# Two weight loads placed behind the stacking transfers, and ten pieces of their product behind the first batch's scores

## The chip, the cores and the metric

One core of one Trainium2 chip runs the kernel. The metric is the device time of the program in microseconds (us), lower being better. The kernel before was run three times: 132.32, 134.62 and 135.81 us, median 134.62 us.

## The reference

One layer of a perceiver-like model on x of 2 batches x 256 rows x 256 features, float32 throughout:

- a layer norm of x, then a causal cross attention with 16 heads of 16 features over the first 256 rows of a context, with an output projection and biases, added to x;
- a layer norm, then a causal attention without heads: q, k and v are each 1024 wide (`w_q`, `w_k`, `w_v`: 1024 x 256), scores q·k / 32, softmax, and `w_o` back to 256 features, added to x;
- a layer norm, then a gated feed-forward network with weights rounded to three values and activations rounded to 8 bits, added to x.

```python
sm = jnp.einsum('nlhd,nshd->nlhs', q, k) / math.sqrt(D)      # first attention, 16 heads
...
q = jnp.einsum('oi,bsi->bso', w_q, in_features)              # second attention
k = jnp.einsum('oi,bsi->bso', w_k, in_features)
scores = jnp.einsum('bqd,bkd->bqk', q, k) / jnp.sqrt(...)
```

## The kernel before, in words

Everything is one program with an order written out by hand for each engine; semaphores join the engines, and an engine that waits holds all that stands behind it in its own order.

**The first weight product.** The second attention's scores need only the 256 x 256 product of `w_q` and `w_k`, so the kernel computes that product once. `wqk(pieces)` (L617) calls `square` (L608): 16 pieces, of which each is one 128-row slice of the long dimension for one half of the output, in PSUM bank 6. A piece is one call and two matmul instructions in the trace (float32, 128x256). The result is copied out by ScalarE (L512) for the second attention, much later.

**The stacking.** The first attention's scores are computed in bfloat16 at more than bfloat16's accuracy: q and k are each split into three bfloat16 parts a, b and c (`split_k`, `split_q`, VectorE), and 96 rows of parts are stacked under each other, so that one matmul over 96 rows sums the products that matter. The parts get to their rows by DMA: `stack_k` and `stack_q` (L290 to L306) issue, for each batch, 6 transfers of k and 6 of q, 128 KB each, SBUF to SBUF, in runs of 256 bfloat16 values. They are shared out to three queues, SyncE (SP), ScalarE (ACT) and GpSimd (POOL), by `K_QUEUE` and `Q_QUEUE`; SP has 7 for either batch. `stacked(b)` (L645) makes TensorE wait for all transfers of batch b.

**The first batch's scores.** `l1(b, units)` (L623) computes a unit of scores: the mask by a matmul (L636), then the heads' scores (L640), 1024 columns in two banks. VectorE takes the row maxima of each unit (`maxima`, L1061), six units for a batch, and a unit may start only when the one two before it has been reduced. After six units VectorE writes `shift`, TensorE turns it (`shift_turn`, L651), ScalarE copies it out, and SP stacks it (`stack_shift`, L342) for the second pass over the scores (`l2`, L663).

**SP's queue.** SP loads x, bqk, wq, wv and then the two weights of the product, `wsq` and `wsk` (1 MB each, contiguous 8 KB a partition). Then it issues its stacking transfers for both batches, then the weights of the other product, `wsv` and `wso` (the same size and shape), then it waits for the shift of batch 0, and then come `wo` and the three feed-forward weights.

**TensorE's order.** Around the change it is: projections of k, q and v; four pieces of the product; wait for batch 0's stack; six units of scores of batch 0, each followed by one piece (pieces 4 to 9); wait for batch 1's stack; unit 0 of batch 1; piece 10; `shift_turn(0)`; the other units of batch 1 with pieces 11 to 15 and the first `l2` units between.

Of the kernel before, what the change touches and what calls it, by code (L numbers as in the profile page):

```python
# [24 lines left out]
P = 128  # L25
# [38 lines left out]
def perceiver_layer(nc, x, ctx_t, wq_t, wk_t, wv_t, wo_t, bqk, bvo, w_q, w_k, w_v, wo2_t, wg_t, wu_t, wd_t, out):  # L64
    with ExitStack() as ctx:
# [3 lines left out]
        def sem(name):  # L69
            return ctx.enter_context(nc.semaphore(name))  # L70


        def view(region, at, shape, dt=F32):

            n = 1
            for d in shape:
                n *= d
            words = n // 2 if dt == BF16 else n
            flat = region[:, at:at + words]
            flat = flat.bitcast(dt) if dt != F32 else flat  # L80
            if len(shape) == 2:
                return flat.rearrange("p (a b) -> p a b", a=shape[0])
            if len(shape) == 3:
                return flat.rearrange("p (a b c) -> p a b c", a=shape[0], b=shape[1])
            return flat
# [16 lines left out]
        wsq_sb, wsk_sb = (view(wqk_region, i * JT * D, [JT, D]) for i in range(2))  # L102
# [87 lines left out]
        def bank(i, n=512):  # L190
            return ps[:, i, 0:n]

        def banks(i, n):
# [3 lines left out]
        ld = {n: sem("ld_" + n) for n in ("x", "ctx", "wk", "wq", "wv", "wo", "bqk", "bvo",  # L197
                                          "wsq", "wsk", "wsv", "wso", "wg", "wu", "wd")}
# [91 lines left out]
        def stack_k(eng, who, b):  # L290

            at = slice(b * L, (b + 1) * L)
            for s in K_QUEUE[b][who]:
                c = K_SLOTS[s]
                eng.wait_ge({"a": k_evac, "b": kb_done, "c": kc_done}[c], KT)
                eng.dma_start(k_stack[16 * s:16 * s + 16, :, at], k_part[c][:, :, at]).then_inc(k_dma[who][b], 16)  # L296

        def stack_q(eng, who, b):
            at = slice(b * L, (b + 1) * L)
            for s in Q_QUEUE[b][who]:  # L300
                c = Q_SLOTS[s]
                if c == "a":
                    eng.wait_ge(q_evac, KT * (b + 1))
                else:
                    eng.wait_ge(qb_done if c == "b" else qc_done, b + 1)
                eng.dma_start(q_stack[16 * s:16 * s + 16, :, at], q_part[c][:, b]).then_inc(q_dma[who][b], 16)  # L306
# [13 lines left out]
        def l1_slot(n):  # L320
            return 2 * (n % 2)
# [3 lines left out]
        @block.sync  # L325
        def _(sp):
            def load(name, dst, src):
                sp.dma_start(dst, src).then_inc(ld[name], 16)

            load("x", x_sb[:], x.rearrange("b (t p) d -> p (b t) d", p=P))  # L330
            load("bqk", bqk_sb[:], bqk.rearrange("p (a m) -> p a m", a=2))
            load("wq", wq_sb[:], wq_t.rearrange("(k p) n -> p k n", p=P))
            load("wv", wv_sb[:], wv_t.rearrange("(k p) n -> p k n", p=P))
            load("wsq", wsq_sb[:], w_q.rearrange("(p k) n -> p k n", p=P))
            load("wsk", wsk_sb[:], w_k.rearrange("(p k) n -> p k n", p=P))
            for b in range(NB):
                stack_k(sp, "sp", b)
                stack_q(sp, "sp", b)
            load("wsv", wsv_sb[:], w_v.rearrange("(p k) n -> p k n", p=P))
            load("wso", wso_sb[:], wo2_t.rearrange("(p k) n -> p k n", p=P))  # L340

            def stack_shift(b):  # L342
                sp.wait_ge(sht_evac, b + 1)
                sp.dma_start(q_stack[SLOT_ROWS:STACK, :, b * L:(b + 1) * L], shift_t[:, b, :]).then_inc(shift_dma[b], 16)

            stack_shift(0)
            load("wo", wo_sb[:], wo_t.rearrange("(k p) n -> p k n", p=P))
            load("wg", wg_sb[:], wg_t.rearrange("(k p) n -> p k n", p=P))
            load("wu", wu_sb[:], wu_t.rearrange("(k p) n -> p k n", p=P))
            load("wd", wd_sb[:], wd_t.rearrange("(k p) n -> p k n", p=P))  # L350
            stack_shift(1)
            for r in range(NT):
                sp.wait_ge(o_done, r + 1)
                sp.dma_start(out[r // QT, (r % QT) * P:(r % QT + 1) * P, :], o_sb[:, r, :]).then_inc(o_dma, 16)
            sp.wait_ge(o_dma, 16 * NT)
# [196 lines left out]
        def _(pe):  # L552
# [55 lines left out]
            def square(dst, left, right, pieces, done):  # L608

                for i in pieces:  # L610
                    m, k = i // JT, i % JT
                    last = mm(dst[:, m * D:(m + 1) * D], left[:, k, m * P:(m + 1) * P], right[:, k, :],  # L612
                              start=(k == 0), stop=(k == JT - 1))
                    if i == KT * JT - 1:
                        last.then_inc(done, 1)

            def wqk(pieces):  # L617
                square(bank(6), wsq_sb, wsk_sb, pieces, a_done)
# [4 lines left out]
            def l1(b, units):  # L623

                for u in units:
                    qt, h0, nh, nk = L1_UNITS[u]
                    n = NL1 * b + u
                    s = l1_slot(n)
                    if n == 1:
                        pe.wait_ge(qb_done, NB)  # L630
                    if n >= 2:
                        pe.wait_ge(l1_drained, n - 1)
                    half = nh // 2
                    for j in range(2):
                        heads = bank(s + j).rearrange("p (h k) -> p h k", h=half)
                        mm(heads[:, :, nk - P:nk], ident16[:], mask16[:].unsqueeze(1).to_broadcast([P, half, P]),  # L636
                           start=True, stop=False, skip_group_check=True)
                        for i in range(half):
                            h = h0 + j * half + i
                            last = mm(heads[:, i, :], q_stack[0:SLOT_ROWS, h, b * L + qt * P:b * L + (qt + 1) * P],  # L640
                                      k_stack[0:SLOT_ROWS, h, b * L:b * L + nk], start=False, stop=(i == half - 1),
                                      skip_group_check=True)
                    last.then_inc(l1_done, 1)

            def stacked(b):  # L645
                for queue, dma in ((K_QUEUE[b], k_dma), (Q_QUEUE[b], q_dma)):
                    for who, slots in queue.items():
                        if slots:
                            pe.wait_ge(dma[who][b], 16 * len(slots))
# [183 lines left out]
                    last = mm(bank(GATE_BANK[r], D), hq_t[:, r, f, :], wt[:, f, :], start=(f == 0), stop=(f == FT - 1))  # L833
                last.then_inc(down_done, 1)

            pe.wait_ge(ld["wsq"], 16)
            pe.wait_ge(ld["wsk"], 16)
            pe.wait_ge(kb_done, KT)
            wqk(range(0, 4))
            pe.wait_ge(xt_evac, NB)  # L840
            stacked(0)
            for u in range(NL1):
                l1(0, [u])
                wqk([4 + u])
            stacked(1)
            l1(1, [0])
            wqk([10])
            shift_turn(0)
# [536 lines left out]
```

## Time and profile before

| | |
|---|---|
| runs of the kernel before | 132.32, 134.62, 135.81 us; median 134.62 us |
| the profiled execution | span of 133.5 us from its first to its last instruction; the page gives no other time for it |
| TensorE (PE) busy | 99.0 us, 74% of the span |
| VectorE (DVE) busy | 101.3 us, 76% |
| ScalarE (ACT), GpSimd (POOL) busy | 43.1 us, 49.0 us |
| DMA | 10206 packets, 13.53 MB, mean 101 GB/s |
| mean granted TensorE clock | 0.898 of full speed |

The profiled execution lies between the fastest and the median run: its span is 1.1 us under the median. Rows of the trace are given in microseconds from the span's start. The granted clock is 1.00 (2.4 GHz) or 0.50 (1.2 GHz); a figure between is a mean over a stretch. A DMA share over 1 means that packets' times overlap on an engine.

### The profile page before, as it was taken

What the parts mean: (1) busy time and instruction counts of PE and PEld (TensorE: products, weight loads), DVE (VectorE), ACT (ScalarE), POOL (GpSimd) and SP (SyncE); (2) the same over time, 40 slices, a digit from 0 to 9 for tenths busy, and PEclk for the clock granted to TensorE, in tenths of its full rate; (3) what the DMA queues carried; (4) which work ended last, traced back from release to release, by engine and by line L of the source; (5) the groups of instructions that cost most, each with busy time, mean ns of one, the idle gap of its engine ahead of it and who ended that gap; (6) DMA issues with size and microseconds to landing.
All of it is one profiled execution on the core that took longest, in us unless ns stands there. A gap on an engine that the chain in (4) does not pass through costs nothing.

```text
span 133.5 us, 1769 instructions
## 1 busy us (share of the span) xinstructions
PE 99.0 (74%) x640; PEld 69.8 (52%) x640; DVE 101.3 (76%) x232; ACT 43.1 (32%) x84; POOL 49.0 (37%) x51
## 2 busy tenths in 40 slices
PE   3989994004999999999993206789797886189992
PEld 3935882003675777558761006567676531035880
DVE  0399992000499999597999999997759899999892
ACT  2115310000000168566581001110521798053740
POOL 7900396000000037354789999500000007614300
PEclk9999999955599999999999655799999999856999
DMA  3999999999992099700000000000000000000004
GB/s 60 376 333 412 186 165 160 156 125 160 206 388 110 24 377 403 230 7 0 5 2 0 0 0 0 0 5 0 0 0 0 0 2 0 0 0 0 5 4 153
DMA packets 10206, 13.53 MB, mean 101 GB/s; under 512 B 822, under 2 KB 8598, under 8 KB 9686
## 3 DMA queue, kind: packets, MB, share of 16 engines
q1 hardware_dynamic: 8134, 11.06, 30.0%
q10 hardware_dynamic: 1776, 1.57, 5.8%
q0 software_dynamic: 288, 0.79, 3.8%
q8 instruction: 5, 0.08, 0.3%
q14 instruction: 3, 0.02, 0.1%
HBM read 9.70 MB, written 0.52 MB: 77 GB/s over the span
## 4 chain that ended last, share of the span: by engine, by line
DVE 42%; PE 37%; DMA 14%; issue 3%; ACT 2%; DVEq 0%
DMA q_region<-probs_region 10%; PE ps L612 7%; DVE vareps L994 6%; PE ps L562 6%; DVE tern L1292 5%; DVE xn L1008 5%; PE ps L796 4%; DMA in_region<-x 4%; DVE negmax L1061 3%; DVE rstd L1001 3%; PE ps L640 3%; PE ps L674 3%; DVE stats L965 3%; DVE wqk_x_region L1008 3%; PE ps L833 3%
## 5 line engine op out<-in xcount | busy, mean ns | idle before, releaser
L1061 DVE TENSOR_REDUCE negmax<-ps 128x4 f32<-128x1024 f32 (+1 forms) x12 | 14.1, 1220 | 14.9 <-PE ps L640 14.9
L386 POOL TENSOR_SCALAR_AFFINE_SELECT probs_region<-probs_region 128x256 f32<-128x256 f32 x16 | 8.4, 528 | 30.9 <-ACT probs_region L455 30.4
L636 PE MATMUL ps<-mask,ident 128*128 128x256 bf16 (+1 forms) x24 | 8.4, 349 | 10.3 <-DMA q_region<-probs_region 10.3
L399 POOL TENSOR_TENSOR probs_region<-wqk_region,probs_region 128x1024 f32<-128x1024 f32 x2 | 4.7, 2344 | 25.8 <-ACT wqk_region L447 25.7
L455 ACT ACTIVATE probs_region<-ps 128x512 f32<-128x512 f32 x16 | 9.1, 598 | 8.5 <-PE ps L674 8.4
L796 PE MATMUL ps<-tern,xq_t 128*128 128x512 bf16 x32 | 10.2, 460 | 1.5 <-ACT probs_region L496 1.0
L612 PE MATMUL ps<-wqk_region 128*128 128x256 f32 x32 | 10.2, 418 | 0.0
L994 DVE SCALAR_TENSOR_TENSOR vareps<-rstd,nhalf 128x1 f32<-128x1 f32 x36 | 9.7, 316 | 0.4
L640 PE MATMUL ps<-k_region,q_region 96*128 96x128 bf16 (+1 forms) x64 | 9.8, 269 | 0.0
L447 ACT ACTIVATE shift_t<-ps 48x256 bf16<-48x256 bf16 x2 | 0.7, 372 | 26.6 <-PE ps L562 26.6
L612 PE MATMUL ps<-wvo_region 128*128 128x256 f32 x32 | 9.1, 391 | 0.0
L562 PE MATMUL ps<-ident,xn 128*128 128x128 f32 x8 | 2.0, 360 | 9.4 <-DVE xn L1008 9.4
L636 PEld LDWEIGHTS ps<-mask,ident 128*128 128x128 bf16 x24 | 2.5, 106 | 12.0 <-issue 11.0
L674 PE MATMUL ps<-q_region,k_region 99*128 99x256 bf16 (+1 forms) x64 | 8.5, 247 | 0.1
L640 PEld LDWEIGHTS ps<-k_region,q_region 96*128 96x128 bf16 x64 | 6.4, 111 | 2.6 <-issue 1.6
L1008 DVE TENSOR_SCALAR xn<-xn_region,mv,rstd 128x256 f32<-128x256 f32 x4 | 7.1, 1817 | 0.1
L296 POOL DMA_DIRECT2D k_region<-probs_region x5 | 3.7, 886 | 8.7 <-DVE probs_region L1029 8.7
L796 PEld LDWEIGHTS ps<-tern,xq_t 128*128 128x128 bf16 x32 | 3.2, 112 | 7.0 <-issue 3.8
L674 PEld LDWEIGHTS ps<-q_region,k_region 99*128 99x128 bf16 x64 | 4.8, 99 | 3.4 <-ACT probs_region L455 1.0
L386 POOL TENSOR_SCALAR_AFFINE_SELECT wqk_region<-wqk_region 128x512 f32<-128x512 f32 x8 | 5.2, 650 | 3.7 <-ACT wqk_region L455 3.6
L559 PE MATMUL ps<-ones,ident 128*128 128x128 f32 x22 | 4.6, 398 | 2.3 <-POOL ident L369 2.3
L496 ACT ACTIVATE probs_region<-ps,gscale 128x512 f32<-128x512 f32 x8 | 5.2, 684 | 3.5 <-PE ps L796 3.3
(143 smaller groups left out, 245.6 us busy)
## 6 DMA issues: line engine op xcount, KB each, us to landing
wqk_region<-w_q SPq DMA_DIRECT2D x1, 1024.0 KB, 9.9
wqk_region<-w_k SPq DMA_DIRECT2D x1, 1024.0 KB, 13.4
wvo_region<-w_v SPq DMA_DIRECT2D x1, 1024.0 KB, 14.4
wvo_region<-wo_t SPq DMA_DIRECT2D x1, 1024.0 KB, 15.3
wg_sb<-wg_t SPq DMA_DIRECT2D x1, 1024.0 KB, 5.0
wu_sb<-wu_t SPq DMA_DIRECT2D x1, 1024.0 KB, 7.1
wd_sb<-wd_t SPq DMA_DIRECT2D x1, 1024.0 KB, 9.6
k_region<-probs_region SPq DMA_DIRECT2D x7, 128.0 KB, 6.3
```

Source lines behind the costliest of these rows:

```text
L386: pool.affine_select(out=diag, in_=diag, compare_op=ALU.is_ge, fill=0.0, base=0, pattern=[[0, unit[2]], [1, P]], channel_multiplier=-1).th ...
L455: act.activation(l2_probs(b, L2_UNITS[n]), l2_bank(b, n, L2_UNITS[n]), ACT.Exp, scale=X_SCALE)\
L562: return mm(dst, src, ident, start=True, stop=True, is_transpose=True)
L612: last = mm(dst[:, m * D:(m + 1) * D], left[:, k, m * P:(m + 1) * P], right[:, k, :], start=(k == 0), stop=(k == JT - 1))
L636: mm(heads[:, :, nk - P:nk], ident16[:], mask16[:].unsqueeze(1).to_broadcast([P, half, P]), start=True, stop=False, skip_group_check=True)
L640: last = mm(heads[:, i, :], q_stack[0:SLOT_ROWS, h, b * L + qt * P:b * L + (qt + 1) * P], k_stack[0:SLOT_ROWS, h, b * L:b * L + nk], start ...
L674: last = mm(dst[:, i, :], k_stack[0:STACK, h0 + i, b * L + kt * P:b * L + (kt + 1) * P], q_stack[0:STACK, h0 + i, b * L + kt * P:(b + 1) * ...
L796: last = mm(bank(first + j), xq_t[:, r, k, :], wt[:, k, j * 512:(j + 1) * 512], start=(k == 0), stop=(k == KT - 1))
L994: mark(dve.scalar_tensor_tensor(out=vareps[:, r:r + 1], in0=rstd[:, r:r + 1], scalar=nhalf[:, r:r + 1], in1=rstd[:, r:r + 1], op0=ALU.mult ...
L1008: dve.tensor_scalar(dst[:, r, :], src[:, r, :], mv[:, r, 0:1], rstd[:, r:r + 1], ALU.subtract, ALU.mult)\
L1061: dve.tensor_reduce(negmax[:, b, qt, h0:h0 + nh], banks(l1_slot(n), 2).rearrange("p (h k) -> p h k", h=nh), AX, ALU.max, negate=True).then ...
L1292: mark(dve.tensor_scalar(tern[i][:], ffn_w[i][:].rearrange("p a n -> p (a n)"), wthr[:, i:i + 1], None, ALU.is_le))
```

## The change

Two edits, and nothing else. On SP the loads of `wsq` and `wsk` move from before the stacking transfers to behind them. On TensorE the two waits for these loads move from before the first scores to behind the first batch's scores; of the product, pieces 0 to 3 no longer stand ahead of these scores and pieces 4 to 9 no longer between their units, but all ten stand in a row behind the wait for batch 1's stack and ahead of batch 1's first unit.

```diff
             load("wv", wv_sb[:], wv_t.rearrange("(k p) n -> p k n", p=P))
-            load("wsq", wsq_sb[:], w_q.rearrange("(p k) n -> p k n", p=P))
-            load("wsk", wsk_sb[:], w_k.rearrange("(p k) n -> p k n", p=P))
             for b in range(NB):
                 stack_k(sp, "sp", b)
                 stack_q(sp, "sp", b)
+            load("wsq", wsq_sb[:], w_q.rearrange("(p k) n -> p k n", p=P))
+            load("wsk", wsk_sb[:], w_k.rearrange("(p k) n -> p k n", p=P))
             load("wsv", wsv_sb[:], w_v.rearrange("(p k) n -> p k n", p=P))
             load("wso", wso_sb[:], wo2_t.rearrange("(p k) n -> p k n", p=P))
...
-            pe.wait_ge(ld["wsq"], 16)
-            pe.wait_ge(ld["wsk"], 16)
             pe.wait_ge(kb_done, KT)
-            wqk(range(0, 4))
             pe.wait_ge(xt_evac, NB)
             stacked(0)
             for u in range(NL1):
                 l1(0, [u])
-                wqk([4 + u])
+            pe.wait_ge(ld["wsq"], 16)
+            pe.wait_ge(ld["wsk"], 16)
             stacked(1)
+            wqk(range(0, 10))
             l1(1, [0])
             wqk([10])
             shift_turn(0)
```

## Rows read from the trace of the kernel before

**Rows 1.** The chain that ended last: start us, length us, what.

```profile
17.59 14.01 DMA q_region<-probs_region
31.60 0.24 issue
36.37 0.85 PE ps L612 x2
37.92 4.63 DVE negmax L1061 x4
43.48 0.29 PE ps L562 x2
60.40 0.63 PE ps L562 x4
92.17 1.31 PE ps L612 x6
```

**Rows 2.** Timeline of TensorE: start us, us, engine, line, operation, shapes, count [idle before].

```profile
19.63 1.89 PE L612 MATMUL ps<-wqk_region 128*128 128x256 f32 x8
31.84 0.59 PE L636 MATMUL ps<-mask,ident 128*128 128x512 bf16 x1 [10.32 <-DMA q_region<-probs_region]
41.56 0.38 PE L636 MATMUL ps<-mask,ident 128*128 128x512 bf16 x1
42.44 0.65 PE L612 MATMUL ps<-wqk_region 128*128 128x256 f32 x2
```

**Rows 3.** Timeline of VectorE, the maxima of both batches.

```profile
33.74 1.23 DVE L1061 TENSOR_REDUCE negmax<-ps 128x8 f32<-128x1024 f32 x1 [12.92 <-PE ps L640]
36.41 1.22 DVE L1061 TENSOR_REDUCE negmax<-ps 128x8 f32<-128x1024 f32 x1 [1.44 <-PE ps L640]
44.80 5.92 DVE L1061 TENSOR_REDUCE negmax<-ps 128x8 f32<-128x1024 f32 x5 [0.24 <-PE ps L640]
```

**Rows 4.** Stretches: us, busy us of each engine (count), TensorE clock, DMA share, GB/s.

```profile
9.50:11.80 2.30, 2.11 (x8) 0.80 (x6) 2.19 (x11) 1.28 (x2) 0.00 (x0) 1.00 0.99 399
16.00:32.00 16.00, 5.68 (x27) 4.66 (x26) 4.68 (x10) 0.84 (x2) 6.07 (x7) 0.84 1.12 151
28.00:32.00 4.00, 0.16 (x1) 0.14 (x2) 0.00 (x0) 0.00 (x0) 0.00 (x0) 0.50 1.21 144
38.00:40.00 2.00, 2.00 (x17) 1.56 (x16) 2.00 (x2) 0.00 (x0) 0.00 (x0) 1.00 1.01 414
43.00:45.00 2.00, 1.61 (x15) 1.13 (x15) 1.71 (x4) 0.38 (x1) 0.00 (x0) 1.00 0.00 0
43.48:60.40 16.92, 16.85 (x167) 11.35 (x167) 14.98 (x14) 9.64 (x19) 6.64 (x14) 1.00 0.57 205
```

**Rows 5.** DMA issues on SP's queue, from the timeline: start us, length of issuing.

```profile
3.70 0.50 SPq L328 DMA_DIRECT2D wqk_region<-w_k  x1
11.77 0.73 SPq L296 DMA_DIRECT2D k_region<-probs_region  x1
24.90 0.93 SPq L306 DMA_DIRECT2D q_region<-probs_region  x1
25.87 1.50 SPq L328 DMA_DIRECT2D wvo_region<-w_v  x1
27.41 1.42 SPq L328 DMA_DIRECT2D wvo_region<-wo_t  x1
44.22 0.87 SPq L344 DMA_DIRECT2D q_region<-shift_t  x1
```

**Rows 6.** DMA issues: KB each, median us from issue to landing (single transfers, and the output's four).

```profile
wqk_region<-w_k SPq DMA_DIRECT2D x1, 1024.0 KB, 13.4
k_region<-probs_region SPq DMA_DIRECT2D x1, 128.0 KB, 4.6
q_region<-probs_region SPq DMA_DIRECT2D x1, 128.0 KB, 13.1
wvo_region<-wo_t SPq DMA_DIRECT2D x1, 1024.0 KB, 15.3
out<-q_region SPq DMA_DIRECT2D x4, 128.0 KB, 1.7
```

## The prediction

> **What bounds the kernel now.** I read the chain of waits first. Around the change it is a DMA until 31.60, a landing of batch 0's stack that TensorE has waited for (10.32 us idle ahead of the first mask matmul at 31.84), then TensorE and VectorE taking turns over batch 0's scores, then VectorE's maxima and the small shift operations, and from `shift_turn(0)` at 43.48 on TensorE alone as far as 60.40 [rows 1, 2]. In the stretch from 43.48 to 60.40 TensorE is busy for 16.85 of 16.92 us [rows 4]: whatever delays `shift_turn(0)` at 43.48 delays the end by as much, because the order behind it does not change.
>
> Then the DMA columns. Loads run at 399 to 414 GB/s. From 16 to 32 us, where only stacking transfers move, the rate is 151 GB/s at a DMA share of 1.12: the DMA engines are full, with little to show for it in bytes [rows 4]. The code stacks 24 transfers of 128 KB, 3.1 MB; at 151 GB/s that is 20 us of full DMA engines, and no other order of loads makes it less.
>
> Last the landings on SP's queue. `w_k` is issued at 3.70 and lands 13.4 us later, at 17.1. The last stacking transfer is issued at 24.90 and lands after 13.1, at 38.0. Behind it come two loads of just the size and shape of `wsq` and `wsk`; the second of them, issued at 27.41, lands after 15.3, at 42.7 [rows 5, 6].
>
> **The change part by part.**
>
> *The loads in their new place.* `wsq` and `wsk` take the place in SP's queue that `wsv` and `wso` had, so 42.7 is when `wsk` lands if the stacking gains nothing. It can gain because 2 MB no longer go ahead of it. Upper bound: the first stacking transfer was issued at 11.77 and landed 4.6 us later, where the output's transfers of 128 KB need 1.7 us [rows 5, 6]; 2.9 us earlier, if that advance were kept to the last transfer. Lower bound: nothing. A loss I exclude, as the same transfers stand ahead on SP's queue as before, less two. I take 1.0 us, nearer to the lower end: of SP's stacking transfers only the first three, k's part a, can be issued before VectorE has made the other parts, the others are issued no earlier than now, and the DMA engines were full behind them anyway. So `wsk` lands at 41.7 (39.8 to 42.7).
>
> *Batch 0's scores without pieces.* The ten pieces moved had cover. Pieces 0 to 3 ran from 19.63 for 1.89 us [rows 2], inside the wait for the stack. Pieces 4 to 9 lay between units whose pace VectorE sets with some 1.22 us a reduction [rows 3]. Taking them out shortens this stage a little: the first reduction starts 1.9 us behind the first matmul (33.74 against 31.84), the second 1.8 us later (they were 2.67 us apart [rows 3], with a piece of about 0.85 us between [rows 1]), and then come five at 1.22 us. Even with a stack as late as before, the last reduction ends near 31.84 + 1.9 + 1.8 + 6.1 = 41.6 instead of 42.55. TensorE runs ahead of it: its last unit may start when the fourth is reduced, near 39.2, and takes under 0.88 us, so it is through near 40. This gain of 1 us is worth nothing, and neither is an earlier stack: TensorE now stands before `wsk` until 41.7, some 1.7 us or more.
>
> *The new path.* From the landing to the first matmul I allow 0.24 us, as after the stack's landing [rows 1]. Ten pieces in a row take 10 x 0.437 us (three pieces, six matmuls, took 1.31 us at the full clock [rows 1]), so 4.37 us. Unit 0 of batch 1 takes 0.88 us (41.56 to 42.44 [rows 2]), piece 10 another 0.44 us. `shift_turn(0)` then starts at 41.7 + 0.24 + 4.37 + 0.88 + 0.44 = 47.63 instead of 43.48: **+4.15 us**. With the landing at 42.7 it is +5.15, with 39.8 it is +2.25.
>
> *What queues behind the new wait.* On TensorE everything: batch 1's scores, `shift_turn(0)`, both `l2` passes. VectorE waits for batch 1's first unit (its five later reductions began at 44.80 [rows 3]), ScalarE for the shift, GpSimd for ScalarE's exponentials. All move together. Batch 0's shift on VectorE is ready by about 42.5, long before 47.6, so it is no longer on the path. SP's stacking of the shift, issued at 44.22 [rows 5], moves to 48.4. Ahead of it in SP's queue now stand `wsv` and `wso` as well: 2.1 MB at 414 GB/s, 5.1 us, so 46.8 when `wsk` lands at 41.7. They are covered by 1.6 us; were that gone, the first `l2` would wait by the difference. Before, the queue was empty then (0 GB/s from 43 to 45 [rows 4]). The feed-forward loads are issued behind the shift's transfer and move with it. SP spends about 3 us on issuing two more loads behind the stacks, at a time when it has nothing else to do until 44.
>
> *Sum.* +4.15 us on the profiled execution: 133.5 to 137.7. That execution's span is 1.1 us under the median of the runs, which I take as what lies around the span and between runs; on the median of 134.62 the forecast is **138.8 us**, 3.1% slower.
>
> **The rivals.**
>
> *The low clock over the ten pieces.* The granted clock was 1.00 before TensorE went idle at about 21.5 and 0.50 from 28 to 32, and a piece took 0.85 us at 36.37 [rows 1, 4]. The new wait is a second idle stretch, directly ahead of the pieces. If the clock falls there, or has not risen by then, up to 10 x 0.41 us for the pieces and 1.3 us for unit 0 and piece 10 are added: 138.8 to 144.2 us, near 141.5 if it lasts for half of that. Against it: the wait is some 1.7 to 3 us, where the fall that the rows show came after a longer one, and TensorE works for about 8 us ahead of it. Chance 0.13.
>
> *The weights come early (not slower).* Place: the landing of `wsk`; it decides at 40.25, where the delay is 2.7 us, 2% of the time. It needs 2.45 of the 2.9 us that the first transfer could gain to be kept through 20 us of full DMA engines, or the weights not to queue behind the other rings' transfers. For it: w_k's landing at 17.1 came late against the 3.70 of its issue, and stacking transfers on the same queue stood behind it. Against it: that the stacks' rate from 28 to 32, long after, is no better than the mean from 16 on [rows 4]. At 39.8 it gives 136.9 us, at 37.6 no change, 134.6 us. Chance 0.15.
>
> *The stacking itself gets fast (faster).* If the low rate of the stacking were an after-effect of the bulk loads, and the transfers ran at the 400 GB/s of loads without them, issuing would bound them: the last one issued at 24.90 would land at 26.6 (1.7 us as the output's), two weights 5.1 us later at 31.7, and `shift_turn(0)` would start 5.93 us behind that, at 37.6. That is 5.9 us earlier than now, 128.7 us. VectorE's part would allow it, as batch 0's stack would be there by about 21. Against it: 144 GB/s from 28 to 32, with a DMA share of 1.21, when no load had been in flight since 17.1 [rows 4]. Chance 0.05. (The Trainium skill, DMA: Bandwidth & Descriptors, Specifications, puts the smallest transfer for line rate at 512 B, which is just the run of these transfers; by that rule this rival would be the forecast. The measured 151 GB/s contradicts it here, and the sum goes by the measurement.)
>
> That the change does nothing, because some other wait ends last at 47.6, I give 0.01: no row has one.
>
> **How the numbers follow.** The forecast, a landing between 40.25 and 42.7 at the full clock, has 0.66 and gives 137.3 to 139.8. The range of 135.8 to 142.3 us adds the upper part of the early weights and the lower part of the low clock; the runs' own spread, 132.32 to 135.81, lies within what that allows. Left out are the fast stacking (0.05), the earliest weights (about 0.06) and the longest low clock (about 0.06). A measurement of this kernel can tell about 2% from no change. Slower by over 2%: the forecast and the low clock, 0.79. Within 2%: the early weights and the last case, 0.16. Faster: 0.05.
>
> **What would show it.** Right: TensorE's longest waits name the DMA into wqk_region ahead of the first product matmul, for 1.7 to 3 us; `wsk` lands between 40.5 and 42.7; twenty product matmuls stand in a row for 4.4 us; `shift_turn(0)` starts near 47.6 and everything behind it keeps its spacing. Wrong: `wsk` there before batch 0's last unit ends on TensorE (the landing step), a granted clock of 0.50 across the pieces (their price), a DMA rate well over 160 GB/s from 17 on (the third rival), or later stages that give back part of the delay, which the step from 43.48 to 60.40 rules out.

## The result and the profile after

The change makes the kernel **slower by 10%**: 146.62 us (146.03 to 147.11, 4 runs) against 135.22 us (132.32 to 138.73, 4 runs), ratio 1.1016 with a 95% interval of 1.0887 to 1.1145. Here and below, a time is the median of all runs, while a ratio with an interval leaves out the slow executions that every kernel has now and then, so it need not be the quotient of the medians. The forecast was slower by 3.1%, 138.8 us, in a range up to 142.3: the sign was right, the size was not. The profiled execution has a span of 144.7 us, 11.2 more than before.

The time of a run is some 2.1 us more than its span (146.81 us for the 144.7 here). So the profiled execution of the kernel before, with its span of 133.5, was one of about 135.6 us: it was slower than the median of 134.62, and did not lie between the fastest run and the median. Differences between two spans are not touched by that.

The chain of waits of the changed kernel (start us, length us, what) answers to [rows 1]:

```profile
29.09 17.02 DMA wqk_region<-w_k
46.11 0.09 issue
46.20 7.21 PE ps L612 x20
54.78 0.22 PE ps L562 x2
71.68 0.63 PE ps L562 x4
```

The wait that now ends last is no longer the stack's: it is that for the product's second weight, `wsk`, which lands at 46.1. Behind it stand twenty product matmuls, 7.2 us long, and `shift_turn(0)` near 54.7. From there to the transposes at 71.68 it is 16.9 to 17.0 us, as in [rows 1]; nothing on that way gave anything back.

TensorE's timeline, answering to [rows 2] (start us, us, line, operation, count, [idle before and what ended it]):

```profile
29.71 0.58 PE L636 MATMUL ps<-mask,ident 128*128 128x512 bf16 x1 [9.30 <-DMA q_region<-probs_region]
46.20 7.21 PE L612 MATMUL ps<-wqk_region 128*128 128x256 f32 x20 [8.35 <-DMA wqk_region<-w_k]
53.25 0.38 PE L636 MATMUL ps<-mask,ident 128*128 128x512 bf16 x1
54.71 0.29 PE L562 MATMUL ps<-ident,shift 128*48 128x128 bf16 x2
```

Batch 0's scores start at 29.71, 2.1 us earlier than before, and TensorE then idles for 8.35 us before the weights. Stretches, answering to [rows 4] (length; busy us and instructions of TensorE's matmuls, its weight loads, VectorE, ScalarE and GpSimd; granted clock, DMA share, GB/s):

```profile
16.00:32.00 16.00, 6.70 (x34) 5.03 (x33) 5.67 (x12) 0.95 (x3) 6.62 (x7) 0.76 1.05 116
38.00:41.34 3.34, 0.00 (x0) 0.00 (x0) 1.97 (x6) 0.00 (x0) 0.00 (x0) 1.00 1.10 222
42.00:46.00 4.00, 0.00 (x0) 0.00 (x0) 0.00 (x0) 0.00 (x0) 0.00 (x0) 0.50 1.02 424
46.20:53.25 7.05, 7.05 (x21) 5.69 (x21) 0.00 (x0) 0.00 (x0) 0.00 (x0) 0.62 0.52 216
```

Two things stand there. The stacking runs at 116 GB/s from 16 to 32 us, not at 151. And TensorE's granted clock falls from 1.00 to 0.50 while it waits; over the ten pieces it is 0.62 in the mean.

DMA issues (KB, us from issue to landing), the last stacking transfer alone and the two weights, answering to [rows 6]:

```profile
q_region<-probs_region SPq DMA_DIRECT2D x1, 128.0 KB, 16.5
wqk_region<-w_q SPq DMA_DIRECT2D x1, 1024.0 KB, 16.0
wqk_region<-w_k SPq DMA_DIRECT2D x1, 1024.0 KB, 17.0
```

The last stacking transfer was issued at 24.86, as early as before, and landed at 41.4 instead of 38.0; `w_k`, issued at 29.09, landed at 46.1. Of these 3.4 us, 0.6 belong to the whole execution: its first stacking transfer was issued at 12.37 and not at 11.77, since its first load took longer. From the first stacking issue to the last landing it is 29.0 us, where before it was 26.2; this time is called the stacking time from here on.

The ledger of `shift_turn(0)`, 54.71 against the 47.63 that the sum gave: the landing 4.4 us late (46.1 for 41.7) and the pieces 2.7 us longer (7.05 for 4.37). That is the 7.1 us that the sum lacked; with the 4.15 that it had, it is the 11.2 of the result.

### The profile page after: what moved, and what is told of

It reads as the page before. It is cut to its first block, busy times and chain, and to the rows that moved or that the text cites. A ratio compares the mean times of both kernels' runs of the same rounds, so it can differ in the third digit from the quotient of the medians.

```text
span 144.7 us, 1769 instructions
## 1 busy us (share of the span) xinstructions
PE 102.3 (71%) x640; PEld 72.0 (50%) x640; DVE 101.4 (70%) x232; ACT 43.1 (30%) x84; POOL 49.0 (34%) x51
## 4 chain that ended last, share of the span: by engine, by line
DVE 35%; PE 33%; DMA 17%; SPq 7%; issue 3%; ACT 3%; DVEq 0%
DMA wqk_region<-w_k 12%; PE ps L612 10%; DVE vareps L993 6%; PE ps L562 5%; DVE tern L1291 4%; DVE xn L1007 4%; PE ps L796 4%; SPq L306 4%; DMA in_region<-x 4%; DVE rstd L1000 3%; DVE stats L964 3%; DVE wqk_x_region L1007 2%; SPq L296 2%; PE ps L833 2%; PE ps L674 2%
## 5 line engine op out<-in xcount | busy, mean ns | idle before, releaser
L612 PE MATMUL ps<-wqk_region 128*128 128x256 f32 x32 | 10.9, 484 | 8.4 <-DMA wqk_region<-w_k 8.4
L612 PEld LDWEIGHTS ps<-wqk_region 128*128 128x128 f32 x32 | 7.4, 251 | 9.9 <-issue 8.6
L640 PE MATMUL ps<-k_region,q_region 96*128 96x128 bf16 (+1 forms) x64 | 10.3, 277 | 0.0
```

## The experiments

The theory is that the delay has three terms: ten uncovered pieces, weights that land late because the stacking itself got slower, and the low clock. Its rivals are the new place of the pieces alone, and what queues behind the stacking. The runs were made in several rounds, and the kernel before was run again in each; its time moved between 134.1 and 137.6 us from round to round, so a difference of 1 or 2 us between kernels of two rounds shows nothing by itself.

**TensorE's order alone** (e1)**.** SP's queue as before, TensorE's order as after (the edit as against after, shortened):

```diff
+            load("wsq", ...); load("wsk", ...)
             for b in range(NB): stack_k(sp, "sp", b); stack_q(sp, "sp", b)
-            load("wsq", ...); load("wsk", ...)
```

> TensorE's order of after, SP's loads in the order of before: the weights land near 17, so the ten pieces in a row never wait. Theory (the delay of after is the late weights and the low clock over the pieces, 4.4 + 2.7 us, on top of ten uncovered pieces): the first batch's scores end near 40 on TensorE, ten pieces take 4.4 us, the first shift transpose starts near 46 instead of 43.5 and the kernel is 2 to 3 us slower than before. Rival (the new place of the pieces alone is the cost, by the clock or by the waits behind it): 8 us slower or more.

Measured: 138.53 us (137.32 to 140.43), ratio 1.0285 (1.0117 to 1.0454) against the kernel before. The timeline of TensorE:

```profile
32.67 0.59 PE L636 MATMUL ps<-mask,ident 128*128 128x512 bf16 x1 [12.86 <-DMA q_region<-probs_region]
40.84 4.48 PE L612 MATMUL ps<-wqk_region 128*128 128x256 f32 x20
46.63 0.29 PE L562 MATMUL ps<-ident,shift 128*48 128x128 bf16 x2
```

The pieces stand in a row without a wait, at the full clock, 4.5 us, and `shift_turn(0)` is 3.15 us later than before; 0.8 of that is a stack that landed later in this execution. So the order of the pieces is worth some 2.3 us, within the 2 to 3 us expected (3.4 by the medians), and the rest, 70 to 80% of the loss, comes with SP's queue.

**Without the idle stretch** (e2)**.** After, with dummy matmuls in the wait:

```diff
                 l1(0, [u])
+            keep_warm(34, 7)
             pe.wait_ge(ld["wsq"], 16)
```

> After, with 34 dummy matmuls of 128x128 into a free PSUM bank ahead of the wait for the weights, so that TensorE is not idle from 38 to 46. Theory: the granted clock stays at 1.00 across the wait, the ten pieces take 4.4 us instead of 7.2, the kernel is 2.8 us faster than after (about 8 us slower than before); the weights land at 46 as in after. Rival (the pieces are slow for another reason, such as the transfers still in flight): pieces stay near 7 us, no gain.

Measured: 144.23 us (142.31 to 145.84), ratio 1.0641 (1.0487 to 1.0796) against the kernel before; by the medians it is 2.4 us under after, of another round. Stretches of TensorE's wait and of its pieces:

```profile
38.00:45.30 7.30, 6.63 (x60) 6.44 (x58) 1.16 (x5) 0.00 (x0) 0.00 (x0) 1.00 1.04 359
45.41:49.90 4.49, 4.49 (x21) 3.88 (x22) 0.00 (x0) 0.00 (x0) 0.00 (x0) 1.00 0.88 359
```

With TensorE busy in the wait the clock stays at 1.00 and the pieces take 4.5 us instead of 7.05. So it is the low clock that makes the pieces long, by 2.6 us here; the transfers beside the pieces (359 GB/s) do not.

**The 2 MB ahead again** (e3)**.** After, with the same two loads in the old place too, into `wg_sb` and `wu_sb`, which are loaded later; these data are not used. (The edit is shortened; the waits ahead of those later loads are left out.)

```diff
             load("wv", ...)
+            load("d0", wg_sb, w_q); load("d1", wu_sb, w_k)     # 1 MB each
             for b in range(NB): stack_k(sp, "sp", b); stack_q(sp, "sp", b)
             load("wsq", ...); load("wsk", ...)
```

> After, with two loads of the same 2 MB in the old place as well, into the room of two feed-forward weights that are loaded later; their data are not used. Theory A (the bulk ahead leaves the DMA engines at different points, and engines out of step move the stacking transfers faster than engines in step): the stacking is as in before, 150 GB/s from 16 to 32, last transfer landed near 38 and the product's second weight near 43, some 3 us earlier than in after although 2 MB more are moved; the kernel gains about 3 us on after, or more if the shorter wait leaves the clock up. Rival B (what slows the stacking is what queues behind it, 4 MB of loads instead of 2): stacking and landings stay as in after, 41 and 46, or later by up to 5 us.

Measured: 145.40 us (144.50 to 145.58), ratio 1.0804 (1.0718 to 1.0891) against the kernel before: with 2 MB *more* to move, no slower than after. The stretch from 16 to 32 us, and then, from the DMA issues, the second weight:

```profile
16.00:32.00 16.00, 3.79 (x18) 3.00 (x16) 4.67 (x9) 0.84 (x2) 6.08 (x7) 0.71 1.12 129
```

```profile
wqk_region<-w_k SPq DMA_DIRECT2D x1, 1024.0 KB, 15.7
```

Stacking at 129 GB/s; its last transfer lands at 39.5 (25.0 + 14.5), 27.8 us from the first issue, and `wsk` at 44.6. That is 1.2 us of stacking time and 1.5 us of the landing, where the theory wanted 3.

The same kernel once more:

> After with the 2 MB ahead as well, once more. Theory (bulk ahead puts the engines out of step, and the rate then varies from one execution to the next): last stacking landing between 38 and 40, before 41.4 of after. Rival (4 MB behind instead of 2 slow it): 39.5 again or later, with a rate of 125 GB/s from 20 to 32.

Measured: 145.56 us, 139 GB/s, 27.7 us of stacking, `wsk` at 44.3. In time it is no faster than after, which took 145.15 us in a later run (below). And the kernel before once more:

> The kernel before once more, for a second look at its stacking: if the rate of 150 GB/s from 16 to 32 and the last landing near 38 come from the two weights ahead, they return; if they were this one execution's, the last landing moves by 1 us or more.

Measured: 134.16 us, 134 GB/s; the last landing at 39.0 against 38.0, 26.7 us from the first issue. The rate of 151 GB/s on which the argument rested was thus the better of two executions, and the landing of a load in this place moves by 1 to 2 us from one to the next (`wso` at 44.7, not 42.7).

**Engines with unequal work, little bulk** (e4, and e10 milder)**.** Small loads into fewer partitions, so that some DMA engines begin the stacking later (shortened; the waits for these loads stand behind the stacking):

```diff
+            for i, room in enumerate(rooms):          # 8 KB a partition, data not used
+                n = 14 - 2 * i                        # later run: n = (12, 12, 12, 6, 6)[i]
+                load(f"d{i}", room[0:n, :], w_q.rearrange("(p k) n -> p (k n)", p=P)[0:n, :])
             for b in range(NB): stack_k(sp, "sp", b); stack_q(sp, "sp", b)
```

> After, with seven small loads in the old place that give the DMA engines unequal work: 8 KB a partition into 14, 12, 10, 8, 6, 4 and 2 partitions (448 KB in all, data not used), so that some engines get seven descriptors more than others, about 2.3 us at 0.33 us each. Theory A (engines out of step): the stacking's rate from 20 to 32 goes from 114 GB/s back towards 150, its last transfer lands near 38 to 39 instead of 41.4, the product's second weight near 43 instead of 46. Rival B (the amount of bulk ahead or behind matters, not the step): no change against after, landings at 41 and 46.

Measured: 148.15 us (146.25 to 148.64), ratio 1.0938 (1.0777 to 1.1099) against the kernel before; 31.1 us of stacking, the last landing at 42.7. Inconclusive: the 8 KB packets of these loads took not 0.33 us each but most of them more than 1 us, the last of them landed near 18.6, and the engines behind were simply late. The milder stair:

> After, with five small loads ahead of the stacking, three of 8 KB a partition into 12 partitions and two into 6 (384 KB, data not used), so that the DMA engines start the stacking at about three different times some 2 to 4 us apart, as after the 2 MB of the kernel before, and not 10 us as in the stairs run. Theory (engines out of step collide less on the neighbouring rows): the rate from 16 to 32 goes from 116 to 130 GB/s or more and the last stacking transfer lands by 40, against 41.4 in after. Rival (it is something else that the 2 MB ahead do): 116 to 120 GB/s and 41 or later.

Measured: 144.12 us in one run, last landing 39.6, 27.7 us of stacking. The stretch from 16 to 32 us:

```profile
16.00:32.00 16.00, 3.81 (x18) 3.02 (x16) 5.04 (x10) 0.84 (x2) 6.18 (x7) 0.77 1.12 135
```

That is 135 GB/s. In this one run 384 KB ahead did what 2 MB did in the two above (27.8 and 27.7 us), so the number of bytes ahead does not seem to matter. That it matters whether the engines begin the stacking together is the theory's reading, and not shown by it.

**What queues behind** (e11, e12)**.** The kernel before with 2 MB more behind the stacks, and after with 2 MB ahead and 2 MB less behind (shortened; waits ahead of later loads are left out):

```diff
             load("wso", ...)
+            load("d0", wg_sb, w_q); load("d1", wu_sb, w_k)     # e11: kernel before
...
-            load("wsv", ...); load("wso", ...)                 # e12: after with the 2 MB ahead
             stack_shift(0)
+            load("wsv", ...); load("wso", ...)
```

> The kernel before with 2 MB more behind the stacking (4 MB instead of 2, the last two loads' data not used). If the loads that queue behind slow the stacking, its time from the first k transfer's issue to the last landing goes from 26.2 to 26.7 us (before, twice) to 27.7, as in the runs with 2 MB ahead and 4 MB behind. If not, it stays at 26 to 27.

> After with the 2 MB ahead as well, but the other product's two weights moved behind the shift's transfer, so that 2 MB queue behind the stacking as in the kernel before. If what queues behind matters, the stacking takes 26 to 27 us instead of 27.7 or 27.8. If the difference is something else (TensorE's part, or which room the loads ahead go to), 27.7 again.

> After once more: 29 us of stacking again (28.9 and 29.0 in the two runs of this order so far), if that figure belongs to the order and not to one execution.

Measured, as stacking time: 26.0 us for the kernel before with 4 MB behind (139.39 us in one run, 136.86 for the kernel before beside it), 25.3 us with 2 MB ahead and 2 MB behind (145.56 us), 28.3 us for after once more (145.15 us). The first says that what queues behind does not matter, the second would say that it does; together they say that the time varies within the same order. Over all profiled executions with dense rows it is 25.3 to 27.8 us with 2 MB ahead (seven: 26.2, 26.7, 26.3, 27.8, 27.7, 26.0, 25.3) and 28.3 to 29.0 with nothing ahead (29.0, 28.9, 28.3; the two with small loads ahead, 31.1 and 27.7, are in neither group). The groups do not overlap, though only 0.5 us lie between their nearest members; 2 us lie between their means.

The landing of the second weight behind the stacks tells the same more directly. With SP's queue as before (the kernel before twice, e1, e11) it is at 42.8, 44.7, 43.4 and 42.8; with SP's queue as after (after twice, e2) at 46.1, 46.2 and 45.3. So some 2.5 us of the delay come back with the order, and the rest of the 3.4 us between the two first traces belongs to these two executions.

The stretch from 16 to 32 us in the second execution of after:

```profile
16.00:32.00 16.00, 4.00 (x19) 3.18 (x17) 5.03 (x10) 0.84 (x2) 6.12 (x7) 0.69 1.09 120
```

120 GB/s stand beside the 116 of the first. Batch 0's stack does vary: in this second execution of after its scores start at 33.07, not at 29.71, and `wsk` lands at 46.2 all the same.

The kernel with 2 MB behind (e12) also answers a question that was not asked of it. Its `wsk` landed at 42.0, inside the bounds that the prediction gave, so it shows what the sum is worth when the landing is right. TensorE's pieces, and the stretch of these pieces:

```profile
42.07 6.24 PE L616 MATMUL ps<-wqk_region 128*128 128x256 f32 x20 [2.37 <-issue]
```

```profile
42.07:48.31 6.24, 6.24 (x21) 5.06 (x22) 0.00 (x0) 0.00 (x0) 0.00 (x0) 0.73 0.00 0
```

TensorE waited for 2.37 us, within the forecast's 1.7 to 3, and the granted clock fell all the same: it was 1.00 up to 43 us and 0.51 from 43 to 44, 0.73 in the mean over the pieces, which took 6.24 us and not 4.4, with no transfer in flight. `shift_turn(0)` came at 49.62, where the sum with a landing at 42.0 gives 47.9; the low clock is the whole difference. (This kernel's time says nothing on that: its chain runs on through loads behind the shift's transfer, with `wd` landing at 69.3 instead of 56.2.)

**Where the stacks are written** (e5, e6)**.** Each transfer writes 16 neighbouring rows. Slot s can as well take rows s, s+6, ..., s+90: q and k alike, so the sum over 96 rows is the same.

```diff
-k_stack[16 * s:16 * s + 16, :, at]
+k_stack[s:SLOT_ROWS:len(K_SLOTS), :, at]       # q_stack likewise
```

> After, with each stacking transfer written to 16 rows that lie six apart (slot s to rows s, s+6, ..., s+90) instead of 16 neighbouring rows; q and k alike, so the sums over 96 rows are the same. Theory (engines in step all write to the same 16 neighbouring partitions, and that is what holds the stacking at 114 GB/s): spread rows lift the rate from 20 to 32 us to 150 GB/s or more, the last stacking transfer lands by 38 and the product's second weight by 43, 3 us or more off the time of after. Rival (the rows written to do not matter, packets of 512 bytes or the reading side set the rate): landings at 41 and 46 as in after, no gain.

> The kernel before with the same spread rows. Theory: the rate of 150 GB/s from 16 to 32 rises too, by less if engines out of step already spread their writes; batch 0's stack lands before 31.6, and the kernel gains what it lands earlier, since the first scores wait for it. Rival: no change within 2%.

Measured: after with spread rows 136.49 us (135.81 to 137.40), 10 us less than after, ratio 1.0266 (1.0125 to 1.0406) against the kernel before. **The kernel before with spread rows 126.71 us** (125.18 to 128.36, 4 runs) against 135.28 (132.42 to 137.44, 7 runs): 6% faster by the medians, and the two sets of runs do not overlap. The stretch from 16 to 32 us, after with spread rows and then before with spread rows:

```profile
16.00:32.00 16.00, 8.98 (x50) 6.57 (x49) 8.21 (x13) 0.84 (x2) 6.32 (x7) 0.79 1.03 236
```

```profile
16.00:32.00 16.00, 13.11 (x85) 10.17 (x84) 11.38 (x16) 0.84 (x2) 6.48 (x7) 1.00 1.03 228
```

These rates hold loads too, as the stacking is over by 31.6 in both, so the times are the better measure: the stacking takes 19.7 and 19.6 us. In these two executions the order of the loads makes no difference to the stacking any more, so the 2 us were tied to the narrow rows. The timelines of TensorE, in the same order:

```profile
26.58 0.59 PE L636 MATMUL ps<-mask,ident 128*128 128x512 bf16 x1 [6.64 <-DMA q_region<-probs_region]
36.45 6.24 PE L612 MATMUL ps<-wqk_region 128*128 128x256 f32 x20 [1.88 <-issue]
43.99 0.29 PE L562 MATMUL ps<-ident,shift 128*48 128x128 bf16 x2
```

```profile
24.73 0.38 PE L636 MATMUL ps<-mask,ident 128*128 128x512 bf16 x1 [2.90 <-DMA q_region<-probs_region]
33.89 0.29 PE L562 MATMUL ps<-ident,shift 128*48 128x128 bf16 x2 [0.39 <-DVE shift L1068]
```

TensorE's wait for the stack falls from 10.32 [rows 2] to 2.90 us, and its clock holds at 1.00. With fast stacks, too, the change costs 10 us, by its three terms: late weights (`w_k` issued at 27.07 and landed after 9.3, 36.4), low clock over the pieces (6.24 us, behind a wait of only 1.88), pieces without cover.

**How far apart** (e7, e8)**.** The kernel before with rows two and three apart:

> The kernel before with the rows of a stacking transfer two apart (16 rows over 32 neighbours) instead of one apart or six. If the rate is set by how closely the written rows lie together, it comes out between 134 to 151 GB/s (one apart, 16 to 32 us) and 228 (six apart) and the first batch's scores start between 24.7 and 31.8. Rival (any row pattern that is not dense runs at the full rate, or only the six-apart one does): it is at one of the two ends.

> The same with rows three apart (16 rows over 48 neighbours): by the closeness theory above the two-apart kernel's rate and at or under the six-apart one's; by the rival equal to one of them.

One run each. The stretch from 16 to 32 us with rows two apart, then three apart:

```profile
16.00:32.00 16.00, 9.02 (x43) 6.83 (x42) 6.09 (x11) 0.84 (x2) 6.29 (x7) 0.82 1.11 205
```

```profile
16.00:32.00 16.00, 10.17 (x49) 7.68 (x48) 6.68 (x11) 0.84 (x2) 6.60 (x7) 0.82 1.08 173
```

Measured: 131.92 and 131.59 us; 205 and 173 GB/s from 16 to 32, of which the 205 hold loads as well (3.28 MB moved there, more than all 24 transfers have); 22.4 and 22.3 us of stacking, between the 26.0 to 26.7 of dense rows with SP's queue as before and the 19.6 of rows six apart. Closeness counts, by degrees; three apart is no better than two, which the theory did not say.

**All on SP** (e9)**.** The kernel before with spread rows, ScalarE's two transfers of batch 0 on SP:

```diff
-Q_QUEUE = [{"sp": (0, 1, 5), "act": (3, 4), "pool": (2,)}, ...
+Q_QUEUE = [{"sp": (0, 1, 3, 4, 5), "act": (), "pool": (2,)}, ...
```

> The kernel before with rows six apart, and with ScalarE's two q transfers of batch 0 issued by SP instead. In the six-apart kernel batch 0's stack is complete at 24.5, and ScalarE's two transfers, issued at about 17, need 6.8 us to land where SP's need 5.0. If ScalarE's queue is what ends last, the first scores start 1 to 2 us earlier and the kernel is about 1 us faster than the six-apart one (126.7); rival (SP's own queue then ends as late, since it has two more to issue at 0.65 us each): no difference.

Measured: 129.53 us (129.26 to 130.68), ratio 0.9615 (0.9473 to 0.9757) against the kernel before. That is 2.8 us more than with ScalarE's share, but the two kernels ran in different rounds, and the kernel before took 137.55 us in this one and 135.28 in the other, so most of the 2.8 can be the round's. The trace is clearer. TensorE's first scores:

```profile
26.66 0.45 PE L636 MATMUL ps<-mask,ident 128*128 128x512 bf16 x1 [5.04 <-DMA q_region<-probs_region]
```

Batch 0's scores start at 26.66 instead of 24.73, so in these two traces the shared-out queues were worth 1.9 us there. Both expectations missed.

## Why the prediction was wrong, point by point

- **What bounds the kernel**: right as far as it went. The stack's landing, then TensorE from 43.48 on; the delay of `shift_turn(0)` went to the end in full in the profiled pair (11.2 of 11.2 us).
- **The pieces lose their cover**: right; ten pieces in a row at the full clock took 4.48 us against 4.37, and the order alone costs 2.3 us (e1).
- **An earlier stack is worth nothing**: right; it came 2.1 us earlier, and TensorE waited for the weights.
- **The landing of `wsk`: the step that failed.** "A loss I exclude, as the same transfers stand ahead on SP's queue as before, less two." It landed at 46.1, outside the bounds of 39.8 to 42.7 on the side excluded, and at 46.2 and 45.3 in two more executions with this order on SP. The term that stood as a gain of 1.0 us was a loss of 3.4 us, of which some 2.5 belong to the order. The first transfer did gain, as the prediction thought (3.4 us from issue to landing, for 4.6), but the train behind it lost more. The argument counted bytes ahead, and took the rate of the stacking as a constant of the DMA engines ("no other order of loads makes it less"). The runs show that this rate depends on the rows written: the stacking takes 28.3 to 29.0 us without bulk ahead and 25.3 to 27.8 with it, and with spread rows 19.6 and 19.7 whether there is bulk ahead or not. A row that could have warned stood in the prediction, a DMA share of 1.12 at 151 GB/s where loads with a share of 0.99 move 399. Busy engines that move few bytes are a thing to explain before a sum rests on them; asking what would have led to the rows.
- **The clock: the second term that was off.** It was a rival, as a mechanism right, with a chance of 0.13 and a price of up to 5.4 us; in the profile of after it cost 2.7 us. Its chance was held down because a wait of 1.7 to 3 us was shorter than the idle stretch whose fall the rows showed. The wait became 8.35 us, but the late landing is not what made the rival come true: waits of 1.88 us (after with spread rows), 2.37 us (e12) and 2.77 us (e3) were enough for pieces of 6.24, 6.24 and 7.11 us, against 4.48 with no wait (e1). So this reason against the rival failed by itself, and the sum would have been too low with the landing right. The two terms together are the 7.1 us; the clock alone would have given some 141.5 us, inside the range, and it is the landing that took the time out of it.
- **The third rival**, that the stacking gets fast, was given to bulk loads' after-effects and held against by 144 GB/s long after them. That reading was sound: dropping the bulk did not make it fast. The sentence beside it (the Trainium skill, DMA: Bandwidth & Descriptors, Specifications, line rate from 512 B) stays contradicted: even with spread rows, the stretch from 16 to 32 us moves 228 to 236 GB/s with loads included, where loads alone move 424; what holds them back there is not shown.

What stays open is why bulk ahead quickens the stacking with dense rows. That unequally started engines collide less on the same rows fits the small stair (27.7 us against 28.3 to 29.0), but that is one run, inside the range of the loads ahead, 25.3 to 27.8, and the steeper stair was no test. No experiment set the engines' step by itself.

## What to carry to other kernels

Before moving a load behind a train of transfers, ask what sets the train's own rate; full DMA engines at a third of the loads' rate are a finding, not a constant. Stacking by DMA into a few neighbouring partitions was slow here (26 to 29 us for 24 transfers), and a permutation of the contracted rows, the same on both operands, costs no instruction and gave 6%, while the change of order cost 10%. A wait put directly ahead of a row of matmuls can be paid twice, for its length and for the clock that the matmuls then find: waits of 1.9 to 8.4 us made the ten pieces here 1.6 to 3.1 us longer (6.06 to 7.60 us, against 4.48).

## What the hardware showed that was not expected

A transfer of 128 KB in runs of 512 bytes from SBUF to SBUF moved at a rate that depends on the partitions that it writes. Sources, sizes and queues were the same in these runs of the kernel before, and the last transfer was issued at 24.9 to 26.0 in each: 26.0 to 26.7 us for the 24 transfers into 16 neighbouring rows each, 22.4 with rows two apart, 22.3 three apart, 19.6 six apart. The Trainium skill (SBUF — State Buffer, Door 1: The DMA port swizzle) says that a transfer's rate depends on how many of the 16 SBUF ports its partitions reach, and which bits of the partition number pick the port. Counted by its formula, as an estimate, 16 neighbouring rows reach 4 ports, 16 rows two apart 8, six apart 13 or 14. The order of these three agrees with the times; that three apart (8 or 12 ports by the same count, by slot) is no better than two does not follow from it, and no run here shows the ports themselves.
